# Transposes as ordinary matmuls into fp32 PSUM tiles of half as many columns, in a fused attention and ternary FFN kernel

**Profiler page.** The page is one execution under the profiler, slowest core; times in us unless marked ns, Lnnn a source line. Parts: engine busy times, 40 slices in busy tenths (PEclk is TensorE's granted clock), DMA queues, the critical chain, the costliest instruction groups (busy, mean ns, idle before and its releaser), DMA issues.

```text
span 6144.8 us, 84000 instructions; the slowest of 8 cores (6119.3 to 6144.8 us)
## 1 busy us (share of the span) xinstructions
PE 4351.0 (71%) x29422; PEld 2769.5 (45%) x29422; DVE 2483.2 (40%) x3000; ACT 2784.1 (45%) x3804; POOL 1257.5 (20%) x548
## 2 busy tenths in 40 slices
PE   0112677777777777776379888987888788878887
PEld 0101555555555555554055555553444344434444
DVE  4644777777777787774300000001111211121112
ACT  0012555555555555553366666663333333333333
POOL 0031555555555555553000000000000000000000
PEclk8555888888888888878689999998999899999999
DMA  6812223222222222222410000003111111111111
GB/s 232 306 63 111 93 100 105 100 100 100 100 100 103 102 99 101 100 97 74 149 38 8 8 11 8 8 26 103 54 54 45 68 58 54 45 58 68 54 45 52
DMA packets 158049, 492.02 MB, mean 80 GB/s; under 512 B 17610, under 2 KB 99531, under 8 KB 115918
## 3 DMA queue, kind: packets, MB, share of 16 engines
q1 hardware_dynamic: 153038, 419.54, 19.6%
q10 hardware_dynamic: 4608, 67.11, 3.1%
HBM read 369.14 MB, written 117.44 MB: 79 GB/s over the span
## 4 chain that ended last, share of the span: by engine, by line
PE 56%; DVE 12%; issue 11%; ACT 8%; DMA 8%; SPq 2%; POOL 1%; DVEq 1%; ACTq 0%; POOLq 0%; PEldq 0%; PEld 0%
PE pbf L1033 16%; PE pbf L1019 11%; PE pbt L997 7%; PE pbf L758 6%; PE pbf L776 6%; ACT xntok L652 4%; PE pbt L1019 4%; DMA wstB<-wf 3%; DVE xi2fm L990 2%; DMA xst<-x 2%; SPq L256 2%; DVE st_all L577 1%; PE pbf L739 1%; DMA q2sb<-q_scr 1%; PE pbt L697 1%
## 5 line engine op out<-in xcount | busy, mean ns | idle before, releaser
L1025 ACT ACTIVATE expS<-pbf,eb_exp 128x512 bf16<-128x512 f32 x1536 | 1057.2, 689 | 1540.6 <-PE pbf L1019 1527.9
L1033 PE MATMUL pbf<-Vres,expS 128*128 128x257 bf16 x8192 | 1244.6, 276 | 58.2 <-ACT expS L1025 7.8
L1019 PE MATMUL pbf<-q2sb,Kres 128*128 128x512 bf16 x3072 | 946.5, 393 | 400.8 <-DMA q2sb<-q_scr 400.8
L1033 PEld LDWEIGHTS pbf<-Vres,expS 128*128 128x128 bf16 x8192 | 744.3, 98 | 755.0 <-issue 452.6
L446 POOL TENSOR_TENSOR xst<-xst,cC 128x1024 f32<-128x1024 f32 x272 | 609.2, 2259 | 1564.3 <-ACT cC L440 1564.3
L697 PE MATMUL pbt<-c_id,xntok 128*128 128x128 bf16 x2048 | 218.5, 286 | 575.3 <-ACT xntok L652 386.3
L468 POOL TENSOR_TENSOR xitok<-xitok,cB 128x1024 bf16<-128x1024 bf16 x256 | 619.8, 2441 | 2.5 <-DVE xitok L463 2.5
L990 DVE COPY xi2fm<-pbt 128x1024 bf16<-128x1024 bf16 x256 | 165.5, 686 | 999.5 <-PE pbt L984 998.7
L739 PE MATMUL pbf<-xnfm,wqT 128*128 128x256 bf16 x4096 | 511.2, 293 | 62.7 <-ACT xnfm L706 62.7
L1019 PEld LDWEIGHTS pbf<-q2sb,Kres 128*128 128x128 bf16 x3072 | 305.3, 100 | 480.1 <-issue 426.5
L758 PE MATMUL pbf<-xnfm,wkT 128*128 128x256 bf16 x4096 | 498.4, 288 | 9.7 <-ACT qsb L745 9.7
(11 more groups left out here) (106 smaller groups left out, 4420.1 us busy)
## 6 DMA issues: line engine op xcount, KB each, us to landing
xst<-x SPq DMA_DIRECT2D x128, 1024.0 KB, 5.1
xi_scr<-xitok SPq DMA_DIRECT2D x64, 1024.0 KB, 3.9
xi2t<-xi_scr SPq DMA_DIRECT2D x64, 1024.0 KB, 5.1
wstA<-wf ACTq DMA_DIRECT2D x16, 2048.0 KB, 10.9
wstB<-wf ACTq DMA_DIRECT2D x16, 2048.0 KB, 10.9
xslb<-xsl SPq DMA_DIRECT2D x64, 256.0 KB, 6.2
out<-outsb SPq DMA_DIRECT2D x64, 256.0 KB, 2.0
xst<-wk SPq DMA_DIRECT2D x4, 2048.0 KB, 15.8
```

The lines of the kernel that those rows point to most:

```text
L1019: op("tensor", lambda e, d=d, mc=mc, sb_=sbk[b], lt=lt: e.matmul(sb_, K_res[:, d, mc * 128:(mc + 1) * 128], q2_sb[lt % 2][:, d, :], start= ...
L1025: op("scalar", lambda e, sb_=sbk[b], e3=i % 4: e.activation(out=expS[e3][:], in_=sb_, func=ACT.Exp, bias=eb_exp[:]), sem="ER")
L1033: op("tensor", lambda e, lc=lc, e3=e3, mc=mc: e.matmul(pvs(lc, 0, 257), expS[e3][:, lc * 128:(lc + 1) * 128], V_res[:, mc, :], start=(mc = ...
```

**Timings so far.**

| what | value |
|---|---|
| time, median of 2 runs | 6390.99 us (6349.15 to 6432.83) |
| the profiled execution | 6146.3 us, span 6144.8 us |
| busy TensorE matmul, ScalarE, VectorE, GpSimd | 71%, 45%, 40%, 20% of the span |
| 650 to 2950 us (`p1`) | TensorE busy 1674.94 of 2300 us, granted clock 0.83 |
| 4200 to 6144 us (`p2_head(1)`) | TensorE busy 1575.58 of 1944 us, granted clock 0.94 |
| eviction of a transposed group, 128x1024 bf16 | ScalarE 1007 ns x256 (`p1`), VectorE 691 ns x256 (`em_ffn`), medians |

**Reference program.**

```python
xn = layernorm(x)                                # x: 8192 x 4096
# attention, 16 heads of width 256 (32 x 8 blades)
q, k, v = xn @ Wq.T + bq, xn @ Wk.T + bk, xn @ Wv.T + bv
logits = (q_rev * met) @ k.T / 16 + (q_rev @ wk_h) @ k.T
attn_out = softmax(logits) @ v
# FFN with quantized operands
w_q = clip(round(W / mean|W|), -1, 1) * mean|W|
s = max|xn| per token / 127;  x_q = clip(round(xn / s), -127, 127) * s
out = x + attn_out + x_q @ w_q.T
```

**Change tried.** Three places transpose a 128x4096 tile. Each did it in 4 groups of 8 blocks with `is_transpose` into a bf16 PSUM tile of 1024 columns; each now does it in 8 groups of 4 blocks, as an ordinary matmul with the identity, into an fp32 PSUM tile of 512 columns. The evictions copy 512 fp32 elements per partition and there are twice as many. In `p1` four groups instead of two stand ahead of the K projection, and their evictions are placed two by two in ScalarE's program.

```diff
-    pb_t = [es.enter_context(nc.psum_tensor(f"pbt{i}", [128, 1024], BF16)) for i in range(2)]
+    pb_t = [es.enter_context(nc.psum_tensor(f"pbt{i}", [128, 512], F32)) for i in range(2)]
...
         def em_transp(u, g0, g1):
...
-                gt = 4 * u + g
+                gt = 8 * u + g
                 bnk = gt % 2
                 wait("tensor", "TEV", TEV0 + gt - 1)
-                for jx in range(8):
-                    f = g * 8 + jx
+                for jx in range(4):
+                    f = g * 4 + jx
                     op("tensor", lambda e, p=p, f=f, bnk=bnk, jx=jx: e.matmul(
                         pb_t[bnk][:, jx * 128:(jx + 1) * 128],
                         xn_tok[p][:, f * 128:(f + 1) * 128], c_id[:],
-                        start=(jx == 0), stop=(jx == 7), is_transpose=True),
-                        sem=("TPS" if jx == 7 else None))
+                        start=(jx == 0), stop=(jx == 3)),
+                        sem=("TPS" if jx == 3 else None))
...
-            em_transp(t, 0, 2)
+            em_transp(t, 0, 4)
             if t % 2 == 0 and m >= 1:
                 kev = em_proj_k(m - 1)
-            em_transp(t, 2, 4)
+            em_transp(t, 4, 8)
             if t % 2 == 0 and m >= 1:
                 vev = em_proj_v(m - 1)
...
             ch_S1(js[0], p, 0, vw_now)
             evq.pop(0)()
+            evq.pop(0)()
             ch_S1(js[1], p, 1, vw_now)
             ch_S2(js[0])
             evq.pop(0)()
+            evq.pop(0)()
             ch_S2(js[1])
+            evq.pop(0)()
+            evq.pop(0)()
             for f in kev:
                 f()
             evq.pop(0)()
...
             def em_ffn(lc):
-                for gg in range(4):
+                for gg in range(8):
...
                     op("vector", lambda e, gg=gg, bnk=bnk, lc=lc: e.tensor_copy(
-                        out=xi2_fm[:, gg * 8:(gg + 1) * 8, lc * 128:(lc + 1) * 128],
+                        out=xi2_fm[:, gg * 4:(gg + 1) * 4, lc * 128:(lc + 1) * 128],
                         in_=pb_t[bnk][:]), sem="TEV")
```

More of the change, by code:

```diff
@@ L347, in transp32 @@
     def transp32(src_bf, dst, rcslice, tag_rc):
-        for g in range(4):
+        for g in range(8):
             bnk = g % 2
             wait("tensor", "TEV", cnt["TEV"] - 1)
-            for j in range(8):
-                f = g * 8 + j
+            for j in range(4):
+                f = g * 4 + j
                 op("tensor", lambda e, f=f, bnk=bnk, j=j, s=src_bf: e.matmul(
                     pb_t[bnk][:, j * 128:(j + 1) * 128], s[:, f * 128:(f + 1) * 128],
-                    c_id[:], start=(j == 0), stop=(j == 7), is_transpose=True),
-                    sem=("TPS" if j == 7 else None))
+                    c_id[:], start=(j == 0), stop=(j == 3)),
+                    sem=("TPS" if j == 3 else None))
             wait_cur("vector", "TPS")
             op("vector", lambda e, g=g, bnk=bnk, d=dst, rcs=rcslice: e.tensor_copy(
-                out=d[:, g * 8:(g + 1) * 8, rcs], in_=pb_t[bnk][:]), sem="TEV")
+                out=d[:, g * 4:(g + 1) * 4, rcs], in_=pb_t[bnk][:]), sem="TEV")
     wkv_n = [0]
@@ L649, in em_xn @@
             p = u % 2
-            wait("scalar", "TPS", TPS0 + 4 * u)
+            wait("scalar", "TPS", TPS0 + 8 * u)
             selfwait("scalar")
@@ L706, in ev @@
                     op("scalar", lambda e: e.copy(
-                        out=xn_fm2[mp][:, g * 8:(g + 1) * 8,
+                        out=xn_fm2[mp][:, g * 4:(g + 1) * 4,
                                        half * 128:half * 128 + 128],
@@ L731, in em_proj_q @@
             jp = jm % 2
-            wait("tensor", "TEV", TEV0 + 8 * (jm + 1))
+            wait("tensor", "TEV", TEV0 + 16 * (jm + 1))
             out = []
@@ L981, in em_ffn @@
                     wait("tensor", "TEV", cnt["TEV"] - 1)
-                    for j in range(8):
-                        f = gg * 8 + j
+                    for j in range(4):
+                        f = gg * 4 + j
                         op("tensor", lambda e, lc=lc, f=f, bnk=bnk, j=j: e.matmul(
@@ L986, in em_ffn @@
                             xi2_tok[lc % 2][:, f * 128:(f + 1) * 128], c_id[:],
-                            start=(j == 0), stop=(j == 7), is_transpose=True),
-                            sem=("TPS" if j == 7 else None))
+                            start=(j == 0), stop=(j == 3)),
+                            sem=("TPS" if j == 3 else None))
                     wait("vector", "TPS", cnt["TPS"])
                     op("vector", lambda e, gg=gg, bnk=bnk, lc=lc: e.tensor_copy(
-                        out=xi2_fm[:, gg * 8:(gg + 1) * 8, lc * 128:(lc + 1) * 128],
+                        out=xi2_fm[:, gg * 4:(gg + 1) * 4, lc * 128:(lc + 1) * 128],
                         in_=pb_t[bnk][:]), sem="TEV")
@@ L997, in em_ffn @@
                     op("tensor", lambda e, lc=lc, k=k: e.matmul(
-                        pb_t[0][:].bitcast(F32), xi2_fm[:, k, lc * 128:(lc + 1) * 128],
+                        pb_t[0][:], xi2_fm[:, k, lc * 128:(lc + 1) * 128],
                         wiT[:, k, :], start=(k == 0), stop=(k == KCH - 1)),
@@ L1003, in em_ffn @@
                 op("vector", lambda e, lc=lc, t_idx=t_idx: e.tensor_scalar_mul(
-                    out=ffn_sb[lc][:], in0=pb_t[0][:].bitcast(F32),
+                    out=ffn_sb[lc][:], in0=pb_t[0][:],
                     scalar1=sxw[:, t_idx:t_idx + 1]), sem="FFV")
@@ L1010, in p2_head @@
             if hh == 0:
-                sbk += [pb_t[0][:].bitcast(F32), pb_t[1][:].bitcast(F32)]
+                sbk += [pb_t[0][:], pb_t[1][:]]
             nb = len(sbk)
```

**Predicted.** The prediction took waits for PSUM evacuation to bound two of three places: 190 + 135 + about 20 = +345 us, giving 6736 from the timed 6391 or 6490 from the profiled 6146; it took 6690, range 6460 to 6840 at 8 in 10.

**Effect.** The edit cost 6.8% of the run time.

The changed kernel is slower: the ratio of its time to the time before is 1.0677, with a 95% interval of 1.0663 to 1.0692. The medians (6656.46 us after, 6219.29 us before, now over 12 and 10 runs) also hold executions in which one die ran at a lower clock; ratios and differences here leave those out. The profiled executions compare at 6552.4 against 6144.8 us, 407.6 us more.

A forecast was written before the change was run, and what follows sets the result against it.

The forecast's parts named there:

- The copies: Last stage: eight VectorE copies of 512 fp32 elements at 0.6 to 0.75 us each make the 3.7 us stretch 5.8 us.
- The FFN term: Last stage: 2.1 us more from first transpose to first projection matmul in each of 64 FFN blocks, +135 us on TensorE's path.
- The way to the other side: Half-time fp32 copies free the last stage; ordinary matmuls hold TensorE's clock, projections regain 6 us; about 6390 us (within 2%: 7%).
- The projection stage: Even tiles: K projection 5 us later, waiting for ScalarE's first copy, plus 1.1 us behind it; 6.1 us x 31 pairs, +190 us.
- odd tiles cost nothing: Projection stage: in odd tiles the copies lie beside VectorE's chain and add no time.
- The weight preparation: Weight preparation, 16 blocks: about 20 us more from the same copies, partly behind its loads.

**Why the prediction was right in direction and range, and where its sum was off.**

The change costs 6.8% (ratio 1.0677): 408 us between the two profiled executions. The main cause is the FFN block of the last stage, where VectorE's copies cost twice as much and TensorE then lost its clock. There TensorE transposes a 128x4096 tile, VectorE copies it out of PSUM, and 32 matmuls follow that need all of it. The change doubled the number of copies without making one shorter, and behind the longer wait the clock that the throttle grants TensorE was lower: 64 blocks went from 690.1 to 943.1 us in sum, 253 of the 408 us. With this part of the change alone, the kernel took 6411 to 6414 us against 6148 to 6155.

**The copies: right.** The prediction put a VectorE copy of 512 fp32 elements at 0.6 to 0.75 us by the nearest fp32 eviction, and so the stretch from first transpose to first FFN matmul at 3.7 + 2.1 = 5.8 us. It measured 5.91 in the median: a copy of 512 fp32 elements and one of 1024 bf16 elements both take 691 ns. The Trainium skill, page "VectorE: DVE Perf Modes", section "Why PSUM operands drop a tier", says that a PSUM operand keeps a rate of two elements at most, and of one for fp32. The trace agrees: half the elements, the same 691 ns. That an ordinary matmul takes TensorE as long as a transpose held too, 218 against 219 ns in the last stage.

**The FFN term: mis-sized, 135 us forecast, 253 measured.** The step that failed took the 32 matmuls behind the stretch as unchanged. They went from 7.07 to 8.75 us, because the granted clock falls to about half (0.52 in one block) for some 3.4 us at their start: (8.75 - 7.07) x 64 = 108 us that the sum didn't have. The cause is the stretch in which TensorE only transposes in bursts and waits. With each copy of the changed kernel cut to a quarter, so that the stretch lasted 3.94 us, all 64 blocks kept 7.07 us (6321 to 6334 us for the kernel), though the transposes were ordinary matmuls in eight groups. With the old transposes and every copy made twice, the stretch lasted 5.74 us and the matmuls took 8.75 us in the median (6364 to 6367 us against 6137; ten blocks kept 7.07). So the slowdown needs neither the ordinary matmuls nor the fp32 tile; the time that VectorE takes is enough. DMA traffic is not it either: in the kernel before, a block beside DMA engines 0.90 busy kept its clock at 1.00. Whether the length of the stretch or TensorE's idle share in it decides, no run separates.

**The way to the other side: it did not come.** It needed fp32 copies at half the time, and ordinary matmuls that hold the clock up. The first is refuted by the 691 ns. The second did not show: the granted clock of the last stage was lower (0.89 after, 0.94 before). Old transposes kept it at 1.00 through a stretch of 3.70 us and ordinary ones through 3.94; it fell behind 5.74 us of the old kind, in 54 of 64 blocks, as behind 5.91 us of the ordinary kind, in all 64 (in 62 with the FFN part of the change alone). The Trainium skill, page "TensorE: Matmul & The Clock Gate", section "Part 4: PE-mode transpose", says that the full clock does not engage for the transpose mode. By that rule the change would have raised the clock; the rows show no difference between the two kinds.

**The projection stage: the mechanism right, the sum too high, 190 us forecast, 124 measured.** Token tiles go in pairs, and the projections run in the even tile's half, from its normalization to the odd tile's. Four groups ahead of the K projection meet two buffers, so TensorE waits for a ScalarE copy that stands behind VectorE's scaling. The K projection began 6.27 us behind the first transpose instead of 1.66, and 1.1 us more came on behind it; the even half grew by 5.65 us (6.1 forecast). With two groups ahead instead of four in the changed kernel, the ratio fell from 1.0677 to 1.0484 and the even half by 3.4 us. The step that failed said that odd tiles cost nothing: the odd half gave 1.76 us back per pair. Shifted by those 5.65 us, VectorE's scaling of the odd tile no longer ran beside GpSimd (in 31 of 32 tiles) and took 2.41 us instead of 3.59 in the median (4.33 at worst). In the kernel before, with those GpSimd operations cut to 64 columns, the odd half fell from 33.92 to 32.36 us and the kernel by 56 us.

**The weight preparation:** about 20 us forecast, 24 measured, from the two traces alone; no run took it apart.

**The time.** The terms came to 345 us against 408 measured, two errors in opposite directions: the FFN term 118 us too low, the projection term 66 too high. 6690 us was counted from the 6391 us of the two runs known then, and taken under the sum's 6736 because the profiled execution was shorter; more runs put the median before at 6219, and the median after is 6656. That 6690 came so near is luck: the start was too high by more than the change was too low.

**What to carry to other kernels.**

Split an eviction only if the parts get shorter: read the copy's duration by element type, for on VectorE a copy of 1024 bf16 elements cost the same 691 ns here as one of 512 in fp32. Where matmuls wait behind an eviction, price the wait and also the matmuls behind it, by the granted clock of that stretch. Before moving work ahead of a projection, count the buffers it needs and find what stands before the copy that frees the first.

**What the runs showed of the hardware that was not expected.**

- ScalarE and VectorE differ in what a PSUM copy costs. On ScalarE the copy of 512 fp32 elements takes 589 ns and that of 1024 bf16 elements 1007 ns, in the medians; on VectorE both take 691 ns. Doubling the number of copies cost ScalarE 1.17 times the busy time and VectorE twice.
- VectorE's scaling of 128x4096 fp32 in SBUF takes 2.41 us alone and up to 4.33 us beside GpSimd; on 31 of the 32 even tiles, with GpSimd at work beside it, it takes 3.66 to 3.68 us before and after the change. The Trainium skill, page "GPSIMD Engine Reference", section "1. Specifications", says that GpSimd's SBUF interfaces are shared with VectorE, with contention for VectorE instructions in a 2-port mode or with two SBUF inputs. The run with GpSimd's operations cut agrees that the two contend, with all 32 odd scalings at 2.41 to 2.42 us; which mode VectorE was in, no run shows.
- The granted clock of a whole run can mislead. Its mean rose from 0.853 to 0.879 on the slowest core though the kernel got slower, since after the change the record reads 1.00 through the whole weight preparation. The transposes say otherwise: the first eight there take 1.01 us, and in the projection stage eight take 1.01 us where the record reads 0.50 (at 1581.07 us) and 0.61 us where it reads 1.00 (at 1602.59 us).

Busy time by stretch after the change (the third number from the end is the granted clock), and the first transposes of the preparation in its timeline:

```profile
0.00:160.00 160.00, 12.88 (x93) 8.20 (x94) 73.96 (x48) 1.93 (x5) 0.20 (x4) 1.00 0.68 232
```

```profile
89.92 1.01 PE L353 MATMUL pbt<-c_id,wcast 128*128 128x128 bf16 x8 [51.13 <-DVEq L270]
```
